# Half of the unmasked row maxima taken as a base plus a rectified key difference, with four score banks, three maxima banks and one transpose per shift

**Profile.** How to read it: one execution, slowest core, us unless ns; L and a number is a source line. 1 busy time by engine, 2 the same in 40 slices (tenths; PEclk the granted TensorE clock), 3 DMA queues, 4 the chain that set the end, 5 groups by cost and what they waited for, 6 DMA issues and landing times.

```text
span 796.1 us, 15479 instructions
## 1 busy us (share of the span) xinstructions
PE 752.0 (94%) x5168; PEld 504.4 (63%) x5168; DVE 709.1 (89%) x1857; ACT 495.2 (62%) x957; POOL 256.6 (32%) x358
## 2 busy tenths in 40 slices
PE   4999999989999999999999999999999999999996
PEld 3777887888755444455444544444544577888886
DVE  4989989988697999999999999999995459989997
ACT  6454443325324888888888888888888634343451
POOL 1143535027622222333222232255335212433330
PEclk9999999999965999999999999999999999999999
DMA  8100000016843123432133331633323000000001
GB/s 306 53 2 1 1 1 1 1 39 208 240 149 69 30 52 76 91 72 56 36 68 76 77 73 51 143 76 78 69 52 70 16 7 1 1 27 1 27 1 53
DMA packets 23551, 48.83 MB, mean 61 GB/s; under 512 B 3784, under 2 KB 10568, under 8 KB 22960
## 3 DMA queue, kind: packets, MB, share of 16 engines
q1 hardware_dynamic: 23408, 47.78, 23.0%
q10 hardware_dynamic: 64, 0.07, 0.0%
HBM read 19.83 MB, written 14.35 MB: 43 GB/s over the span
## 4 chain that ended last, share of the span: by engine, by line
PE 66%; DVE 19%; issue 5%; ACT 5%; POOL 3%; DMA 1%; PEldq 0%; PEld 0%; SPq 0%; DVEq 0%; ACTq 0%; POOLq 0%
PE att_o_ps L1433 18%; PE att_s_ps L1417 15%; PE att_m_ps L1382 12%; PE ffn_gate L218 5%; PE ffn_up L218 5%; PE ffn_y_ps L351 5%; DVE ffn_h L566 3%; DVE ffn_hs L524 3%; DVE att_scratch L1482 2%; PE att_m_ps L1390 1%; DVE ffn_rank L510 1%; DVE ffn_pair_max L498 1%; DVE ffn_pair_min L499 1%; PE out_y_ps L1173 1%; DVE ffn_first_wins L501 1%
## 5 line engine op out<-in xcount | busy, mean ns | idle before, releaser
L1535 ACT ACTIVATE att_probs<-att_s_ps 128x512 f32<-128x512 f32 x630 | 305.6, 556 | 55.7 <-PE att_s_ps L1417 53.8
L1482 DVE CUSTOM_DVE_ANT_0 att_scratch<-att_m_ps,att_causal 128x512 bf16<-128x512 f32 (+3 forms) x512 | 221.2, 486 | 7.3 <-PE att_m_ps L1382 6.0
L1382 PE MATMUL att_m_ps<-k,q 64*128 64x512 f32 (+3 forms) x768 | 222.5, 398 | 2.8 <-DVE att_maxima L1482 2.1
L1417 PE MATMUL att_s_ps<-q,k 64*128 64x512 f32 (+2 forms) x756 | 210.2, 385 | 2.6 <-ACT att_probs L1535 0.4
L1417 PEld LDWEIGHTS att_s_ps<-q,k 64*128 64x128 f32 x756 | 118.5, 188 | 96.8 <-ACT att_probs L1535 91.4
L1485 DVE TENSOR_REDUCE att_maxima<-att_m_ps 128x1 f32<-128x512 f32 x256 | 161.9, 684 | 8.2 <-PE att_m_ps L1382 8.2
L1433 PE MATMUL att_o_ps<-att_probs,att_vs 128*32 128x512 f32 (+3 forms) x1536 | 159.2, 502 | 3.2 <-POOL att_probs L1574 1.6
L1574 POOL TENSOR_SCALAR_AFFINE_SELECT att_probs<-att_probs 128x512 f32<-128x512 f32 x128 | 80.0, 638 | 246.1 <-ACT att_probs L1535 246.1
L1382 PEld LDWEIGHTS att_m_ps<-k,q 64*128 64x128 f32 x768 | 128.0, 193 | 42.6 <-DVE att_maxima L1482 24.6
L630 POOL TENSOR_TENSOR ffn_hs_lo<-ffn_hs,ffn_hs_hi 128x512 fp32r<-128x512 f32 x48 | 77.0, 1628 | 106.1 <-ACT ffn_hs_hi L427 106.1
L454 ACT ACTIVATE ffn_a<-ffn_h 128x512 f32<-128x512 f32 x64 | 40.5, 633 | 109.1 <-DVE ffn_h L566 109.1
(11 more groups left out here) (118 smaller groups left out, 1158.4 us busy)
## 6 DMA issues: line engine op xcount, KB each, us to landing
q_rows<-qkv_parts SPq DMA_DIRECT2D x16, 512.0 KB, 4.8
q<-q_rows SPq DMA_DIRECT2D x16, 512.0 KB, 4.7
q<-q SPq DMA_DIRECT2D x16, 512.0 KB, 4.3
q<-att_shift_t SPq DMA_DIRECT2D x132, 4.0 KB
k_rows<-qkv_parts SPq DMA_DIRECT2D x8, 256.0 KB, 3.0
k<-k_rows SPq DMA_DIRECT2D x16, 128.0 KB, 5.1
k<-k SPq DMA_DIRECT2D x16, 128.0 KB, 4.8
out_num<-att_sums SPq DMA_DIRECT2D x128, 16.0 KB
```

What stands on the lines that cost most here:

```text
L1382: pe.matmul(m_ps[unit_bank(n)][:, COLUMNS[m]], q[g % 2][m_lane, h, t * P:(t + 1) * P], k[g % 2][m_lane, kc * N:kc * N + cols], start=True, ...
L1417: last = pe.matmul(s_all[S_BANK[n]][:, at:at + w], k[g % 2][lane, kb * P:(kb + 1) * P], q[g % 2][lane, h, qc * N + q0:qc * N + q0 + w], st ...
L1482: dve.tensor_tensor_reduce(out=scratch[bank][:, at], in0=m_ps[bank][:, at], in1=causal[:, N - n:], scale=1.0, scalar=LOWEST, op0=ALU.add, ...
L1535: act.activation(probs[u % len(probs)][:, h, SPAN[u]], s_all[S_BANK[n]][:, SPAN[u]], ACT.Exp, scale=SCALE).then_inc(exp_done, 1)
```

**Old kernel.**

- time, median of 3: 797.12 us (796.9 to 799.27)
- profiled execution, its own time: 797.79 us
- its span: 796.1 us
- TensorE matmul busy: 752.0 us (94%)
- VectorE busy: 709.1 us (89%)
- ScalarE busy: 495.2 us (62%)
- GpSimd busy: 256.6 us (32%)
- mean granted TensorE clock: 0.974

**Task.**

```python
def _L0_attn_ref(x, Wq, bq, Wk, bk, Wv, bv, Wo, bo):
    B, T, C = x.shape                        # 2, 1024, 256; 32 heads of 8, 8 key heads
    q = (x @ Wq + bq).reshape(B, T, NUM_HEADS, HEAD_DIM).transpose(0, 2, 1, 3)
    k = ...; v = ...                         # the same with NUM_KV_HEADS
    q = q * cos + rotate_half(q) * sin
    k = k * cos + rotate_half(k) * sin
    scores = jnp.einsum('bhqd,bhkd->bhqk', q, k_rep) / scale
    scores = jnp.where((kpos > qpos)[None, None], -jnp.inf, scores)
    attn = jax.nn.softmax(scores, axis=-1)
    out = jnp.einsum('bhqk,bhkd->bhqd', attn, v_rep)
    return out.transpose(0, 2, 1, 3).reshape(B, T, C) @ Wo + bo

x = x + 0.5 * ffn(layernorm(x))              # gate, up, 2 of 4 kept, down; width 1024
x = x + attn(layernorm(x))
x = x + 0.5 * ffn(layernorm(x))
```

**Patch.** Four pairs of units per group (8 of the 16 unmasked ones) take their maximum in another way. When the keys are stored, GpSimd also forms the differences of the first 256 and the next 256 keys, 256 further key columns. For a paired unit TensorE scores the second 256 keys into a maxima bank and the 256 differences into a score bank; ScalarE writes the Relu of a pair's differences (512 columns) to a gains tile, and VectorE adds gains and base scores and takes the maximum over 256 columns. The rings change from four maxima and three score banks to three and four, and the difference scores take turns in the score ring. Four transposes of 8 columns per shift become one of 32, the copy is 32x128 instead of 8x512, and two DMAs instead of four write it. Query rows are laid out chunk by chunk, with one load for each chunk. `ORDER` has the new steps (d) and a new interleaving; its m now stands for a bank's fill.

```diff
+    def has_differences(c, u):
+        return u == QM and c % 2 == 0
+    def key_columns(c):
+        start = c * N // T * group_rows.K_COLUMNS
+        return bass.ds(start + c * N % T, N), bass.ds(start + T, DIFFERENCES)
...
-            pool.tensor_tensor(turned[:, u, :], by_cos[:, u, :], by_sin[:, u, :], ALU.add).then_inc(turned_ready, 1)
+            ready = keys_ready if has_differences(c, u) else turned_ready
+            pool.tensor_tensor(turned[:, u, :], by_cos[:, u, :], by_sin[:, u, :], ALU.add).then_inc(ready, 1)
+            if has_differences(c, u):
+                pool.wait_ge(keys_ready, c // 2 + 1)
+                first, second = turned[KV:, u, :DIFFERENCES], turned[KV:, u, DIFFERENCES:2 * DIFFERENCES]
+                pool.tensor_tensor(first, first, second, ALU.subtract).then_inc(turned_ready, 1)
...
+                    if has_differences(c, u):
+                        src = parts[KV:, u, part, :DIFFERENCES].bitcast(F32)
+                        sp.dma_start(k_rows[:, part::PARTS, key_columns(c)[1]],
+                                     src[:, None, :].to_broadcast([KV, PARTS, DIFFERENCES])).then_inc(stored[u][part], 16)
...
-            self.q.append(region.take(f"q{e}", [P, self.QPK, T], F32R))
-            self.k.append(region.take(f"k{e}", [P, T], F32R))
+            self.q.append(region.take(f"q{e}", [P, self.QC, self.QPK, T // self.QC], F32R))
+            self.k.append(region.take(f"k{e}", [P, self.K_COLUMNS], F32R))
...
-        sp.dma_start(self.q[e][self.m_rows].bitcast(F32), self.q_groups[bass.ds(head, 1), :, :, tokens]
-                     .rearrange("g r i t -> r (g i) t")).then_inc(self.m_loaded[e], 16)
-        sp.dma_start(self.k[e][self.m_rows].bitcast(F32), self.k_groups[bass.ds(head, 1), :, tokens]
+        for qc in range(self.QC):
+            part = slice(tokens.start + qc * self.T // self.QC, tokens.start + (qc + 1) * self.T // self.QC)
+            sp.dma_start(self.q[e][self.m_rows, qc].bitcast(F32), self.q_groups[bass.ds(head, 1), :, :, part]
+                         .rearrange("g r i t -> r (g i) t")).then_inc(self.m_loaded[e], 16)
+        columns = slice(b * self.K_COLUMNS, (b + 1) * self.K_COLUMNS)
+        sp.dma_start(self.k[e][self.m_rows].bitcast(F32), self.k_groups[bass.ds(head, 1), :, columns]
                      .rearrange("g r t -> r (g t)")).then_inc(self.m_loaded[e], 16)
...
+    HALF = group_rows.DIFFERENCES
+    CLEAR = [unit for unit in M_UNITS if unit[2] < unit[0] // TPC]
+    PAIRS = 4
+    PAIRED = [unit for i, unit in enumerate(CLEAR) if (i + 1) * 2 * PAIRS // len(CLEAR) != i * 2 * PAIRS // len(CLEAR)]
+    assert 2 * HALF == N and len(PAIRED) == 2 * PAIRS
+    def width(unit):
+        return HALF if unit in PAIRED else unit[3]
...
     AHEAD = 2
-    M_BANKS = 4
-    S_BANKS = 3
+    M_BANKS = 3
+    S_BANKS = 4
+    GAINS = 2
     LAST = GROUPS - 1
-    ORDER = ("smmmssvsmsmmsmvsmstmmsmssmvmsssmm"
-             "mmsmvmsmsmsmvsmsmsmvsmsmmsvsmssms"
-             "msmmmsmmsvssmmmsmvssmmmmtssmsmvsmm")
-    FIRST_MAXIMA = 16
+    ORDER = ("ssmdsmvmsssmmdsmvssmmsssmsmvtmsdm"
+             "msdmsvmsmssmvsmsmsvmssmsmsvsssmms"
+             "smsvtmsssmsmvsmssmvmsm")
+    FIRST_MAXIMA = MU_HALF
     FIRST_TURNS = (26, 11)
+    FIRST_GAINS = 4
+    S_FROM = 38
...
-    top = sb("top", [P, TPC, QPK], F32)
-    shift = [sb(f"shift{i}", [P, TPC, QPK, SHIFT], BF16) for i in range(QC)]
-    shift_rows = sb("shift_t", [32 * (QC - 1) + QPK * SHIFT, N], F32R)
-    shift_t = [shift_rows[32 * qc:32 * qc + QPK * SHIFT] for qc in range(QC)]
+    top = sb("top", [P, QPK, TPC], F32)
+    shift = [sb(f"shift{i}", [P, SHIFT, QPK, TPC], BF16) for i in range(QC)]
+    TURNED = SHIFT * QPK * TPC
+    shift_rows = sb("shift_t", [TURNED * QC, P], F32R)
+    shift_t = [shift_rows[TURNED * qc:TURNED * (qc + 1)] for qc in range(QC)]
     sums = [sb(f"sums{qc}", [P, N], F32) for qc in range(QC)]
     bo = sb("bo", [P, x.shape[2]], F32)
-    t_ps = [ps[:QPK * SHIFT, :N // 2].bitcast(BF16) for ps in m_ps]
+    t_ps = [ps[:TURNED, :P // 2].bitcast(BF16) for ps in m_ps]
...
+    USUAL, FIVE, END = range(S_BANKS), (1, 2, 3, 4, 5), (1, 2, 3)
+    S_BANK, S_USER = {}, {}
+    last_use, last_user = [-1] * len(s_all), [None] * len(s_all)
+    for i, step in enumerate(step for step in ALL_STEPS if step[0] in "sd"):
+        allowed = USUAL
+        if step[0] == "s" and step[1] >= FIVE_HEADS.start:
+            allowed = FIVE if step[1] in FIVE_HEADS else END
+        bank = min(allowed, key=last_use.__getitem__)
+        S_BANK[step], S_USER[step] = bank, last_user[bank]
+        last_use[bank], last_user[bank] = i, step
...
+        keys = slice(HALF, N) if M_UNITS[m] in PAIRED else slice(kc * N, kc * N + cols)
+        pe.matmul(m_ps[unit_bank(n)][:, COLUMNS[m]], q[g % 2][m_lane, t // TPC, h, t % TPC * P:(t % TPC + 1) * P], k[g % 2][m_lane, keys],
                   start=True, stop=True).then_inc(m_done, 1)
+    def gap_scores(pe, n):
+        g, pair = divmod(n, PAIRS)
+        wait_score_bank(pe, ("d", n))
+        for m in (PAIR_AT[pair], PAIR_AT[pair] + 1):
+            t, h, _, _ = M_UNITS[m]
+            last = pe.matmul(s_all[S_BANK["d", n]][:, COLUMNS[m]], q[g % 2][m_lane, t // TPC, h, t % TPC * P:(t % TPC + 1) * P],
+                             k[g % 2][m_lane, T:T + HALF], start=True, stop=True)
+        last.then_inc(gap_done, 1)
     def turn_shift(pe, n):
         pe.wait_ge(shift_ready, n + 1)
         wait_bank(pe, ("t", n))
-        for t in range(TPC):
-            last = pe.transpose(t_ps[turn_bank(n)][:, t * P:(t + 1) * P],
-                                shift[n % QC][:, t, :, :].rearrange("p h s -> p (h s)"), ident_bf[:])
-        last.then_inc(t_done, 1)
+        pe.transpose(t_ps[turn_bank(n)], shift[n % QC][:].rearrange("p s h t -> p (s h t)"), ident_bf[:]).then_inc(t_done, 1)
...
+        if M_UNITS[m] in PAIRED:
+            pair = PAIR_AT.index(FILL_FIRST[FILL_AT[m]]) + g * PAIRS
+            if m in FILL_FIRST:
+                dve.wait_ge(gain_ready, pair + 1)
+            dve.tensor_tensor_reduce(out=scratch[bank][:, at], in0=m_ps[bank][:, at], in1=gains[pair % GAINS][:, at], scale=1.0,
+                                     scalar=LOWEST, op0=ALU.add, op1=ALU.max, accum_out=top_of).then_inc(m_taken, 1)
...
+        def take_gain(n):
+            act.wait_ge(gap_done, n + 1)
+            if n >= GAINS:
+                g, pair = divmod(n - GAINS, PAIRS)
+                act.wait_ge(m_taken, g * MU + PAIR_AT[pair] + 2)
+            act.activation(gains[n % GAINS][:], s_all[S_BANK["d", n]][:], ACT.Relu).then_inc(gain_ready, 1)
...
+        def turned_row(lane, g, qc, part):
+            row = lane.start + ROWS + part
+            return (q[g % 2][row:row + 1, qc].rearrange("r h (t c) -> r (h t) c", c=P).bitcast(F32),
+                    shift_t[qc][part * QPK * TPC:(part + 1) * QPK * TPC].bitcast(F32))
         def load_shift(g, qc):
             sp.wait_ge(shift_t_ready, QC * g + qc + 1)
-            for h in range(QPK):
-                sp.dma_start(q[g % 2][ROWS:ROWS + SHIFT, h, qc * N:(qc + 1) * N].bitcast(F32),
-                             shift_t[qc][h * SHIFT:(h + 1) * SHIFT, :].bitcast(F32)).then_inc(shift_loaded[qc], 16)
+            for part in range(SHIFT):
+                sp.dma_start(*turned_row(s_lane, g, qc, part)).then_inc(shift_loaded[qc], 16)
```

More of the change, by code:

```diff
@@ L1028, in __init__ @@
         self.den_cols = [(rows.stop - rows.start) * N // P for rows in self.ROW_SPANS]
-        self.den_parts = [hole.take(f"out_den_parts{b}", [P, cols], F32) for b, cols in enumerate(self.den_cols)]
+        self.den_parts = [hole.take(f"out_den_parts{b}", [P, cols], F32, over=at + 4 * sum(self.den_cols[:b]))
+                          for b, cols in enumerate(self.den_cols)]
+        assert at + 4 * sum(self.den_cols) <= hole.at
         self.y_ps = y_banks
@@ L1283, in steps @@
[L1283 to L1290, removed]
+                fill = FILL_AT[FIRST_MAXIMA] + n
@@ new lines, in steps @@
+                first = (g + 1 + fill // len(M_FILLS)) * MU
+                for m in range(FILL_FIRST[fill % len(M_FILLS)], FILL_LAST[fill % len(M_FILLS)] + 1):
+                    if first + m < GROUPS * MU:
+                        yield kind, first + m
+            elif kind == "v":
+                if n + g * SU >= LEAD_IN:
+                    yield kind, n + g * SU
+            else:
+                n += (g + 1) * (QC if kind == "t" else PAIRS)
+                if n < GROUPS * (QC if kind == "t" else PAIRS):
+                    yield kind, n
@@ new lines, in lead_in @@
+    def lead_in():
+        heads = 0
+        for n in range(MU + FIRST_MAXIMA):
+            for turn, after in enumerate((FIRST_TURNS[0], MU + FIRST_TURNS[1])):
+                if n == after:
+                    yield "t", turn
+            for pair, at in enumerate(PAIR_AT):
+                if n == FILL_FIRST[FILL_AT[at] - FIRST_GAINS]:
+                    yield "d", pair
+            yield "m", n
```

(49 more changed lines are left out.)

117 lines of the change are left out of this document (63 added, 54 removed).

**Outcome.** Faster: a run takes 1.7% less time than it did.

| | before | after |
|---|---|---|
| time, median | 797.09 us (796.9 to 799.27) | 785.3 us (781.34 to 786.36) |
| profiled execution, its own time | 797.79 us | 786.36 us |
| its span | 796.1 us | 784.4 us |
| period of a group in the steady stretch | 24.12 us | 23.45 us |
| first to sixteenth join of the maxima | 368.85 us | 357.20 us |

The ratio of the times is 0.9832, 95% interval 0.9811 to 0.9852: faster by 1.7%. The prediction was 781 us, range 769 to 801.

A forecast was written before the change was run, and what follows sets the result against it. VectorE was taken to bound the kernel before (about 24.2 us per group), ScalarE after (floor 22.4, with coupling 23.1). 1.1 us less over 15 groups, 16 us in all, gave 781 us, range 769 to 801.

The forecast's parts named there:

- The loads: Attention, per group: VectorE falls from 23.3 to 21.2 us, ScalarE rises from 21.1 to 22.4 us.
- fifteen periods shorter by 1.1 us: Attention groups: the period falls from about 24.2 to 23.1 us, over 15 groups 16 us in all.
- VectorE set the pace before: Attention stretch before: VectorE, busy 48.15 of 50 us, sets a period of about 24.2 us.
- TensorE's 98% was not a full load: Attention before: TensorE has slack, since its score loads wait 91.4 us for exponentials.
- ScalarE would set the pace after: Attention after: ScalarE becomes the fuller engine, its 22.4 us per group being the floor of the period.
- 0.7 us of coupling: Attention after: coupling between engines lifts the period from the floor of 22.4 us to 23.1 us.
- TensorE's waits would cover its new work: Attention, per group: eight more short matmuls, about 1 us, and six fewer transposes fit into TensorE's waits.
- The rival: Value units: VectorE stops some 0.4 us in each of ten per group; period about 25 us, 808 us; slower 0.21.

**Why the prediction was right.**

The time was forecast at 781 us with a range of 769 to 801, and it came out at 785.3 us, faster by 1.7%. The direction was right. The gain was forecast at 16 us, as fifteen periods shorter by 1.1 us, and was 11.8 us, with steady periods shorter by 0.67 us. The mechanism behind it was right only in part, and that the time came out so near was partly luck: by the forecast's own reasoning VectorE held the old kernel, and relieving VectorE alone brought 6 us.

- **The loads were about right.** Forecast were 21.2 us of VectorE and 22.4 us of ScalarE per group; the trace after shows 21.6 and 21.9. Eight reductions over 512 columns (0.60 us apart) became fused passes over 256 (420 ns each), four Relus were added, and the copy of the shift fell from 579 to 275 ns.
- **That VectorE set the pace before was wrong.** It was 96% busy, but with half of the unmasked reductions shortened (half of their keys left out) and nothing else touched the kernel took 791.1 us against 797.0, and the period fell from 24.12 to 23.91 us for 1.75 us less VectorE work. The Trainium skill, Perfetto Trace Analysis, section Identifying the Most-Contended Engine, says to take the engine with the highest occupancy as the one to optimize first, with TensorE's matmul share as a bad measure. Here that rule, followed to VectorE, would have bought 6 us; the measurement decides. The warning about TensorE's share is not borne out in the kernel after: the share there is 99.7% in a 50 us window, and TensorE is the engine whose relief shortened the period.
- **That TensorE's 98% was not a full load, since its loads wait 91.4 us for exponentials, was too easy.** A weight load can wait while the matmul before it runs. Per group the loads wait 7.3 us for the other two engines before and 6.9 after, while by the rows no matmul runs for 0.45 us before and 0.08 after. So the waits were not that much slack, though the rows, with modelled ends, do not say how much there was.
- **That ScalarE would set the pace after, with 0.7 us of coupling, was mis-sized.** The period is 1.6 us above ScalarE's load (23.45 against 21.9), not 0.7. With the Relus cut to 32 columns it fell by 0.11 us, with the fused passes cut to 32 columns not at all. And with TensorE's value matmuls cut by an estimated 3.7 us per group (1,792 of their 4,608 columns per head left out; a unit of 512 columns takes 1.06 us in the timeline, so 9.5 us in all) it fell to 22.12 us and the time to 765.5 us, and only there were VectorE (98%) and ScalarE (96%) nearly full. So a floor by engine loads exists, at about 22.1 us, and TensorE's instruction stream, with its waits for banks, keeps the kernel 1.3 us above it.
- **That TensorE's waits would cover its new work was too easy.** Three extra transposes per shift, six per group, are 0.34 us in the rows and added 0.21 us to the period: the waits absorbed about 40% of this new TensorE work, not all.
- **The rival was real.** The prediction's way to the slower side was three maxima banks, with the detour through ScalarE, stopping VectorE, at 808 us. The rings alone, in the old order, made 849.2 us, with TensorE's waits for VectorE up from 1.4 to 5.4 us per group. In the change the key differences and a new order came with them, and the case did not arise.

The main cause of the gain is the combination and not one of its parts: the kernel after is 1.7% faster than the kernel before, and with the rings alone put back, or the key differences alone undone, it is slower than the kernel before, by 4.6% and 3.7%. In the kernel after, TensorE's loads wait 3.5 us per group for exponentials instead of 5.9, and 3.4 us instead of 1.4 for VectorE. The fourth score bank is what keeps the first low, since with three score and four maxima banks in the same order it is 7.1 us. The lost maxima bank alone does not explain the second, since it is 3.4 us there too. The runs with parts of the change:

| what runs | ratio to before | period, us |
|---|---|---|
| one transpose alone | 1.0009 | 24.10 |
| VectorE's relief alone (half the columns) | 0.9924 | 23.91 |
| both of these, old rings and order | 0.9952 | 23.89 |
| new rings alone | 1.0647 | 27.34 |
| all but the rings | 1.0463 | 26.93 |
| all but the rings and the order | 1.0521 | 26.88 |
| all but the key differences | 1.0369 | 25.83 |
| the same, with half the columns of 8 reductions left out | 1.0157 | 25.04 |
| the change | 0.9832 | 23.45 |

With the old rings and order the kernel stays at 23.9 us when VectorE loses 1.75 us per group, and also when the six transposes go with it. In that state TensorE waits for exponentials and ScalarE for scores (13.0 and 6.7 us in 50 us), which points to the three score banks; that they are the cause is argued and not shown, and TensorE's own stream as the limit there was not tested. The new rings need the key differences: without them, the order's difference steps given back to maxima fills, the kernel took 825.9 us; halving eight of its reductions brought that to 810.2 us, by the ratios 17 us of the 43. The rest would lie in having 36 instead of 32 fills pass through three maxima banks, or in an order that was not made for it; no run separates these two. The Trainium skill, Perfetto Trace Analysis, section Optimization Strategy, says that a gap which repeats on the engine that should be saturated can mean that PSUM was too small for the next tile. This case agrees: TensorE's waits repeat in every period, and the division of seven banks between the two rings alone moved the time by 50 to 52 us, by the ratios.

Open is how much the order is worth by itself in the new rings. The old order in the new rings was measured only without the key differences (ratio 1.0647, 849.2 us). The new order and the single transpose in the same rings, also without them, made 1.0369, so order and transpose together are worth 22 us there. With the key differences the old order was not tried in the new rings.

**What to carry to other kernels.**

An engine that is 96% busy is not shown to be the limit: shorten its work without paying for it elsewhere and see what the period does, before the work is moved to another engine. Where several engines are nearly full and hand work round through a few banks, ring sizes, order and work may have to be changed together. Here the single transpose alone brought nothing, the rings alone cost 52 us, and the key differences and the transpose in the old rings, with the old order fitted to them, cost 42 us, while all of it together gained 13 us by the ratios. A forecast by loads gives the floor (about 22.1 us here). How far above it the period lies is best found by relieving one engine at a time; a wait of TensorE's weight loads is no measure of it by itself, since much of it can pass behind a running matmul.

**What the runs showed that was not expected.**

- A turn's four transposes took 0.39 us of TensorE, and both turns 2.8% of the chain; one for four brought 0.02 us per group. Added again to the kernel after, six per group cost 0.21 us, 35 ns each, where one by itself lasts about 220 ns and each further one in a row adds 57 ns in the rows.
- Most periods repeat to 0.01 to 0.02 us (24.12 before, 23.45 after; a few of the fifteen are up to 4 us longer), so a change of 0.1 us per group is visible in one profile, while the times of whole executions of the kernel after spread over 5 us.
- TensorE was busy 98% before and 99.7% after by the profile's rows, and the period of the latter still fell by 6% when its value matmuls were shortened. Its loads wait 6.9 us in each of those periods: the matmul row does not tell these waits.
